# A new order of gating, turnover, convolutions and decays in a state-space loop

**Profile.** One profiled execution on the slowest core, in us unless ns is written; L12 is line 12 of the kernel. 1 busy time (PEld: TensorE's weight loads), 2 busy tenths in 40 slices (PEclk: granted clock), 3 DMA queues, 4 the chain that ended last, 5 costly groups with the idle time before them and its releaser, 6 DMA issues. The chain is left out here.

```text
span 4376.8 us, 48353 instructions
## 1 busy us (share of the span) xinstructions
PE 3666.0 (84%) x16506; PEld 2450.6 (56%) x16506; DVE 2674.7 (61%) x4158; ACT 1850.6 (42%) x2842; POOL 2174.7 (50%) x1142
## 2 busy tenths in 40 slices
PE   6999999974599996888888888888888867189999
PEld 3555555564566663455555555555555557176666
DVE  5444444447711113888988888888888896751111
ACT  3333232311121113666676667677677642022211
POOL 0000000000233331899999999999999980033332
PEclk8999999975599997889999999999999975569999
DMA  1000000033044443000000000000000005114443
GB/s 61 29 29 29 29 29 24 20 106 104 10 102 121 113 98 105 10 6 15 15 15 15 15 15 15 15 15 15 15 15 10 8 11 156 46 23 120 121 121 65
DMA packets 195572, 206.58 MB, mean 47 GB/s; under 512 B 37824, under 2 KB 182080, under 8 KB 195408
## 3 DMA queue, kind: packets, MB, share of 16 engines
q1 hardware_dynamic: 170832, 169.87, 12.6%
q0 software_dynamic: 24576, 34.62, 4.4%
HBM read 153.01 MB, written 51.45 MB: 47 GB/s over the span
## 5 line engine op out<-in xcount | busy, mean ns | idle before, releaser
L1415 POOL TENSOR_TENSOR b_hc<-b_du,b_b_all 128x1024 f32<-128x1024 f32 x512 | 1199.8, 2365 | 137.0 <-PE b_ps_y L1713 123.7
L1549 ACT ACTIVATE b_ps_a<-b_delta,b_a_log 128x512 f32<-128x512 f32 x1024 | 676.8, 688 | 158.0 <-DVE b_hc L1816 152.9
L1816 DVE TENSOR_TENSOR_SCAN b_hc<-b_ps_a,b_carry,b_hc 128x512 f32<-128x512 f32 x512 | 626.7, 1270 | 58.8 <-ACT b_ps_a L1549 42.8
L1816 DVE TENSOR_TENSOR_SCAN b_hc<-b_ps_a,b_hc 128x512 f32<-128x512 f32 x512 | 607.5, 1214 | 63.2 <-ACT b_ps_a L1549 50.3
L1713 PEld LDWEIGHTS b_ps_y<-b_ident,b_hc 128*128 128x128 f32 x4096 | 513.7, 149 | 139.7 <-issue 76.3
L1713 PE MATMUL b_ps_y<-b_ident,b_hc 128*128 128x128 f32 x4096 | 569.3, 285 | 5.7 <-POOL b_hc L1425 5.6
L1831 DVE TENSOR_TENSOR b_hc<-b_hc,b_ps_c 128x1024 f32<-128x1024 f32 x352 | 423.9, 1204 | 79.6 <-PE b_ps_c L1720 77.6
L228 POOL TENSOR_TENSOR a_sq<-a_hs 128x1024 f32<-128x1024 f32 x16 | 30.9, 1932 | 794.8 <-DVE a_hs L496 794.8
L1425 POOL TENSOR_TENSOR b_hc<-b_hc,b_c_some 128x1024 f32<-128x1024 f32 x160 | 377.7, 2360 | 22.0 <-DVE b_carry L1822 19.9
L360 PE MATMUL a_ring<-a_h,a_w_mlp 128*128 128x512 f32 x768 | 349.5, 616 | 0.0
L281 ACT ACTIVATE a_g<-a_ring,a_table 128x512 f32<-128x512 f32 x96 | 66.0, 687 | 467.5 <-PE a_ring L360 467.5
(11 more groups left out here) (386 smaller groups left out, 6163.1 us busy)
## 6 DMA issues: line engine op xcount, KB each, us to landing
f_w<-in_f_w SPq DMA_DIRECT2D x32, 1024.0 KB, 7.9
g_w<-in_f_w SPq DMA_DIRECT2D x32, 1024.0 KB, 7.9
b_xr<-x SPq DMA_DIRECT2D x17, 512.0 KB, 4.4
a_xt<-in_x SPq DMA_DIRECT2D x16, 512.0 KB, 3.8
a_xr<-in_x SPq DMA_DIRECT2D x16, 512.0 KB, 4.6
x<-a_yt SPq DMA_DIRECT2D x16, 512.0 KB, 3.2
f_xt<-x SPq DMA_DIRECT2D x16, 512.0 KB, 4.4
rows_tab<-f_xn SPq DMA_DIRECT2D x16, 512.0 KB, 3.2
```

The costliest lines, as they stand in the source:

```text
L1415: eng.tensor_tensor(hc[:, u % RING], du[:, Hu % 2, 2 * i:2 * i + 2], b_all[:, n].unsqueeze(1).broadcast_to([P, 2, CH]), ALU.mult).then_inc ...
L1549: eng.activation(ps_a[:, q % BANKS], delta[:, H % 2, 2 * i + j], ACT.Exp, scale=a_log[:, 2 * i + j, n:n + 1]).then_inc(a_ready, 1)
L1816: eng.tensor_tensor_scan(h, ps_a[:, (2 * m + j) % BANKS], h, first, ALU.mult, ALU.add).then_inc(scanned, 1)
```

**Starting point.**

| what | value |
|---|---|
| median of 3 runs | 4376.91 us (4375.91 to 4378.45) |
| the profiled execution, and its span | 4378.57 us, 4376.8 us |
| granted TensorE clock, mean of the span | 0.883 |
| GpSimd busy in the span | 2174.7 us (50%) |
| VectorE busy in the span | 2674.7 us (61%) |
| TensorE busy in the span | 3666.0 us (84%) |
| ScalarE busy in the span | 1850.6 us (42%) |

**Reference program.**

```python
def _selective_scan(u, delta, A, Bm, Cm, D):
    dA = jnp.exp(delta[..., None] * A)
    dBu = delta[..., None] * Bm[:, :, None, :] * u[..., None]
    def step(h, inp):
        dA_i, dBu_i, C_i = inp
        h = dA_i * h + dBu_i
        y = jnp.einsum('bdn,bn->bd', h, C_i)
        return (h, y)
    ...
    return y + u * D
x_and_res = x @ W_in
x_in, res = jnp.split(x_and_res, 2, axis=-1)
x_conv = silu(_causal_dw_conv(x_in, conv_w, conv_b))
x_dbl = x_conv @ W_x
dt, Bm, Cm = jnp.split(x_dbl, [DT_RANK, DT_RANK + N_STATE], axis=-1)
delta = jax.nn.softplus(dt @ W_dt + b_dt)
A = -jnp.exp(A_log)
y = _selective_scan(x_conv, delta, A, Bm, Cm, D)
return y * silu(res) @ W_out
```

**Modification.** Five things are done. (1) VectorE issues `gated` ahead of the first scan of its step. (2) In the step of a turn TensorE does its fills first and `add`, with `start_sum`, after them. (3) `start_sum` no longer multiplies by a diagonal matrix of D: ScalarE computes u * D (`times_d`, two activations of 128x512 in each turn), and TensorE transposes it into `ps_y` with the identity. (4) ScalarE reads a convolution out two steps after its first half, and no longer in the very step of its second half. (5) ScalarE computes a step's two decays ahead of that step's reads of `side`.

```diff
@@ -1196,7 +1196,7 @@
              ("delta", 0, 1), ("delta", 1, 1), ("delta", 2, 1), ("delta", 3, 0), ("b", 0, 1), ("b", 1, 0), ("b", 2, 1),
              ("b", 3, 0), ("b", 4, 1), ("b", 5, 0), ("c", 0, 1), ("c", 1, 0), ("c", 2, 1),
              ("gate", 0, 0), ("gate", 1, 1), ("gate", 2, 0), ("gate", 3, 1))
-    READ_AFTER = 1
+    PARTS = {"convolve": 2}
 
     def has(H, s, name, k):
 
@@ -1209,7 +1209,7 @@
         return 0 <= H < NH - 1
 
     def fills_of(H, s):
-        return [(name, k) for name, k, b in FILLS.get(s, ()) if has(H, s, name, k)]
+        return [(name, k) for name, k, b in FILLS.get(s, ()) if 0 <= H and has(H, s, name, k)]
 
     def goal(H, name, k):
 
@@ -1255,7 +1255,6 @@
         a_log = sb("a_log", [P, KI, NS])
         ident = sb("ident", [P, P])
         diag_conv = sb("diag_conv", [P, KI, KC, P])
-        diag_d = sb("diag_d", [P, KI, P])
         pick_i = sb("pick_i", [P, BC], U32)
         pick_r = sb("pick_r", [P, 2], U32)
         pick_f = sb("pick_f", [P, BC])
@@ -1275,6 +1274,7 @@
         tail = sb("tail", [P, KI, PAD])
         soft = xin[:, :, 0:CH]
         xc = sb("xc", [P, 2, KI, CH])
+        xc_d = sb("xc_d", [P, 2, CH])
         sres = sb("sres", [P, 2, TB, DI])
         xd = sb("xd", [P, CH])
         minus_mid = sb("minus_mid", [P, 3 * BC], BF16)
@@ -1305,7 +1305,7 @@
         ln_steps, inv_ready, stats_ready, rows_ready = sem("ln_steps"), sem("inv_ready"), sem("stats_ready"), sem("rows_ready")
         side_done, side_read = [sem("side_done0"), sem("side_done1")], [sem("side_read0"), sem("side_read1")]
         tail_saved = sem("tail_saved")
-        xc_ready, gates_ready = sem("xc_ready"), sem("gates_ready")
+        xc_ready, gates_ready, xc_d_ready = sem("xc_ready"), sem("gates_ready"), sem("xc_d_ready")
         high_ready, dt_ready, mid_left, mid_ready, low_left = sem("high_ready"), sem("dt_ready"), sem("mid_left"), sem("mid_ready"), sem("low_left")
         soft_exp, soft_ready = sem("soft_exp"), sem("soft_ready")
         delta_ready, du_ready = sem("delta_ready"), sem("du_ready")
@@ -1512,6 +1512,17 @@
                 eng.wait_ge(low_left, G + 1)
                 eng.activation(parts[0:3 * BC, G % 2], side[0:3 * BC, b], ACT.Copy).then_inc(side_read[b], 1)
 
+            def times_d(turn):
+
+                G, i = divmod(turn, 2)
+                eng.wait_ge(xc_ready, G + 1)
+                if turn:
+                    eng.wait_ge(added, NS * (turn - 1) + 1)
+                for j in range(2):
+                    c = 2 * i + j
+                    ins = eng.activation(xc_d[:, j], xc[:, G % 2, c], ACT.Copy, scale=tab[:, 2, c:c + 1])
+                ins.then_inc(xc_d_ready, 1)
+
             def soft_exps(G):
                 wait_taken(eng, G, "delta", 2)
                 wait_taken(eng, G, "delta", 3)
@@ -1570,13 +1581,19 @@
                 read_out(0, name, k)
                 if name == "delta" and k == 0:
                     low(0)
+            times_d(0)
             norm_scale(1, OTHER_ROWS)
             norm_rows(1)
             for m in range(LAST + STEPS):
                 H, s = divmod(m, STEPS)
-                for name, k in fills_of(H, s - READ_AFTER):
-                    if name != "xdbl":
-                        read_out(goal(H, name, k), name, k)
+                for q in (2 * m + 3, 2 * m + 4):
+                    if q < 2 * LAST:
+                        decay(q)
+                for ago in (2, 1):
+                    Hf, sf = divmod(m - ago, STEPS)
+                    for name, k in fills_of(Hf, sf):
+                        if name != "xdbl" and PARTS.get(name, 1) == ago:
+                            read_out(goal(Hf, name, k), name, k)
                 if H < NH - 1:
                     if s == 22:
                         high(H + 1)
@@ -1584,15 +1601,13 @@
                         middle(H + 1)
                     if s == 24:
                         low(H + 1)
-                if s == 0 and H >= 1:
-                    for name, k in fills_of(H - 1, STEPS - 1):
-                        read_out(goal(H - 1, name, k), name, k)
-                for q in (2 * m + 3, 2 * m + 4):
-                    if q < 2 * LAST:
-                        decay(q)
+                if H < NH and s == 9:
+                    times_d(2 * H + 1)
                 if H < NH and s == 17:
                     silus(H)
                 if H < NH - 1:
+                    if s == 22:
+                        times_d(2 * H + 2)
                     if s == 26:
                         soft_exps(H + 1)
                     if s == 27:
@@ -1694,11 +1709,11 @@
 
                 H, i = divmod(turn, 2)
                 after(eng, y_read, turn)
-                eng.wait_ge(xc_ready, H + 1)
+                eng.wait_ge(xc_d_ready, turn + 1)
                 for t in range(TB):
                     for j in range(2):
-                        eng.matmul(ps_y[:, t, j * P:j * P + P], xc[:, H % 2, 2 * i + j, t * P:t * P + P], diag_d[:, 2 * i + j],
-                                   start=t % 2 == 0 and j == 0, stop=False, skip_group_check=True)
+                        eng.matmul(ps_y[:, t, j * P:j * P + P], xc_d[:, j, t * P:t * P + P], ident[:, :],
+                                   start=t % 2 == 0 and j == 0, stop=False, is_transpose=True, skip_group_check=True)
 
             def add(m):
 
@@ -1730,7 +1745,8 @@
                     take_off(0, minus_low, mid_ready, low_left)
             for m in range(LAST + STEPS):
                 H, s = divmod(m, STEPS)
-                if 0 <= m - ADD_LAG < LAST:
+                turned = s % NS == ADD_LAG
+                if 0 <= m - ADD_LAG < LAST and not turned:
                     add(m - ADD_LAG)
                 if H < NH - 1:
                     if s == 21:
@@ -1750,6 +1766,8 @@
                         xdbl(G, range(0, KI // 2))
                     else:
                         fill(G, name, k)
+                if 0 <= m - ADD_LAG < LAST and turned:
+                    add(m - ADD_LAG)
                 if m < LAST and not by_pool(m):
                     spread_c(m)
 
@@ -1792,8 +1810,8 @@
             eng.tensor_scalar(pick[:, :], pick_f[:, :], pick_rf[:, 0:1], None, ALU.is_equal).then_inc(setup, 1)
             for c in range(KI):
                 for k in range(KC):
-                    eng.tensor_scalar(diag_conv[:, c, k], ident[:, :], taps[:, c, k:k + 1], None, ALU.mult)
-                eng.tensor_scalar(diag_d[:, c], ident[:, :], tab[:, 2, c:c + 1], None, ALU.mult).then_inc(setup, 1)
+                    ins = eng.tensor_scalar(diag_conv[:, c, k], ident[:, :], taps[:, c, k:k + 1], None, ALU.mult)
+                ins.then_inc(setup, 1)
             eng.tensor_scalar(minus_mid[0:3 * BC, BC:], ident[0:3 * BC, BC:3 * BC], -1.0, None, ALU.mult)
             eng.tensor_scalar(minus_low[0:3 * BC, 2 * BC:], ident[0:3 * BC, 2 * BC:3 * BC], -1.0, None, ALU.mult).then_inc(setup, 1)
             eng.wait_ge(a_exp, 1)
@@ -1842,12 +1860,12 @@
 
             for m in range(LAST + ADD_LAG + 1):
                 H, s = divmod(m, STEPS)
-                if m < LAST:
-                    scan(m, 0)
                 if s == ADD_LAG and H >= 1:
                     gated(2 * H - 1)
                 if s == NS + ADD_LAG and H < NH:
                     gated(2 * H)
+                if m < LAST:
+                    scan(m, 0)
                 if 1 <= m <= LAST and (m - 1) // STEPS % 2 == 0:
                     keep_carry(m - 1)
                 if m < LAST:
```

**Forecast.** The prediction took GpSimd as the fullest engine, stopped mostly by slots of `hc` that TensorE had not freed. Its terms, 43 + 24 - 15 = 52 us won, gave 4325 us, range 4255 to 4395.

**Outcome.** The edit cost 3.6% of the run time.

| kernel | median us | ratio to before, 95% interval |
|---|---|---|
| before | 4377.5 (4375.9 to 4378.5) | |
| after | 4535.7 (4533.4 to 4541.1) | 1.0363 [1.0346, 1.0381] |

The change makes the kernel 158 us slower. The profiled execution of the kernel after has a span of 4531.7 us and a mean granted clock of 0.861. Its lines are numbered anew: L1834 is the scan (L1816 before), L1849 the product with C (L1831), L1735 the spread of C (L1720), L1728 the add (L1713), L1715 the start of the sum (L1700), L1858 the gating (L1840), L1560 the decay (L1549), L1690 and L1676 are fills (L1675 and L1661). L1415, GpSimd's product with B, and the ScalarE lines that read the side banks (L1461 a convolution, L1480 B, L1484 C) keep their numbers.

What follows compares the result with a forecast made beforehand.

Steps and rivals of the forecast that it cites:

- The turn, put at 43 us: Middle turn of each of 16 pieces: gating ahead of the scan saves 1.3 us, sixteen transposes 1.4 us; about 43 us.
- the turn that was put at little: The other turn of a piece: GpSimd has other work there, so it should give little.
- The convolution reads, put at 24 us: ScalarE reading convolutions a step later, behind the decays, removes most of its wait; 1.5 us a piece reaches GpSimd, 24 us.
- The coupling, put at 15 us of loss: Reads behind decays free the side banks later, so TensorE fills them and spreads C later; 15 us taken off.
- The prediction's own rival: Bank reads behind their step's scan: ten steps a piece lose 0.6 us each, 96 us, giving 4406 us; slower, chance 0.24.

**Why the prediction was wrong.**

**The main cause.** The kernel takes 4535.7 us instead of 4377.5 because ScalarE computes a step's two decays ahead of its reads of the two side banks, the PSUM banks that TensorE fills for the next piece. With that order alone put into the kernel before it took 4480.9 us (+104); with that order alone taken out of the changed kernel it took 4342.3 us (-35 against before, -193 against the changed kernel). The second decay of a step overwrites a bank that the step's second scan must have read, so every read of a side bank now stands behind that scan. TensorE needs those reads for its next fills, spreads C only behind the fills, and VectorE needs C before it goes on to the next scan. VectorE's idle time ahead of the products with C rose from 79.6 to 300.8 us, while the idle time ahead of its scans fell from 122.0 to 30.5 us, as they no longer wait for decays (93 us before), and that ahead of the gatings rose by 28 us: 158 us net, the whole difference. Where TensorE spread C ahead of the fills, all else as in the changed kernel, 109 us came back, 60 of them at the turns at the end of a piece; where only the first decay went ahead, 106 us did.

**What bounds the loop.** The prediction started from GpSimd as the fullest engine, 461.7 of 500 us, and valued everything by what reaches GpSimd's wait for free slots, 65 us in 1000. The reading of the trace was right, but it counted waits that were there and not the ring that the change could close. VectorE, at 443.3 of 500 us, was nearly as full, and the loss came through it: GpSimd's waits for slots rose to 130.7 us in 1000 as a result, and with the decays put back behind the reads they were 54.9 us. The Trainium skill (Perfetto Trace Analysis, Identifying the Most-Contended Engine and Optimization Strategy) advises to optimize the engine with the highest occupancy first, and to find what the gaps on it wait for. In the trace before that named GpSimd and TensorE's adds; the gaps that grew most were VectorE's, by 221 us ahead of the products with C.

**The turn, put at 43 us.** The step was that gating ahead of a scan takes off 1.3 us and a cheaper start of the sum 1.4 us, at the turn in the middle of each of 16 pieces, and that the turn at the end of a piece should give little. With the decays put back behind the reads, the other four parts together won 35 us, and GpSimd's wait at a middle turn was all but gone (4.47 us before, 0.22 us then). The size came near, but not by these terms. At the middle turn the earlier gating won nothing: TensorE waited 3.10 us for it in both kernels. The trace of the kernel before shows why:

```profile
2636.70 1.89 ACT L1494 ACTIVATE b_sres<-b_sres 128x2048 f32<-128x2048 f32 x1
2638.68 1.23 DVE L1840 TENSOR_TENSOR b_yg<-b_ps_y,b_sres 128x1024 f32<-128x1024 f32 x1 [0.18 <-issue]
```

ScalarE finished the gates (L1494) at 2638.59 us, 0.1 us ahead of the gating, so the scan of 1.28 us ahead of it was time in which the gating could not have run. Issued earlier, the gating stood and waited for the gates (1.38 us in the kernel with the decays put back, 2.10 us in the changed one). In the changed kernel its order made no difference: put behind the scan again, 4537.7 us against 4535.7. The start of the sum fell from 3.46 to 1.09 us, where the prediction reckoned with 16 transposes in 2.08 us. Partly this is because the 16 records of the old start stood for 8 products, so that there are 8 transposes, and partly because TensorE's granted clock was 0.57 on average in the 3.46 us and 1.00 in the 1.09 us. At 1.00 an old start took 2.05 us, at one turn of the kernel before with the decays ahead alone.

More was won at the turn that was put at little. There the spread of C stands behind the start of the sum, and VectorE waits for C. The start of the sum, the spread and the product with C at the end of a piece, in the kernel before:

```profile
2699.07 3.78 PE L1700 MATMUL b_ps_y<-b_diag_d,b_xc 128*128 128x128 f32 x16 [5.35 <-DVE b_yg L1840]
2704.80 0.38 PE L1720 MATMUL b_ps_c<-b_parts,b_pick 96*128 96x512 bf16 x1
2705.22 1.22 DVE L1831 TENSOR_TENSOR b_hc<-b_hc,b_ps_c 128x1024 f32<-128x1024 f32 x1 [2.72 <-PE b_ps_c L1720]
```

With the decays put back behind the reads and the other four parts kept:

```profile
2683.50 1.97 PE L1715 MATMUL b_ps_y<-b_ident,b_xc_d 128*128 128x128 f32 x8
2686.72 0.38 PE L1735 MATMUL b_ps_c<-b_parts,b_pick 96*128 96x512 bf16 x1
2687.95 1.20 DVE L1849 TENSOR_TENSOR b_hc<-b_hc,b_ps_c 128x1024 f32<-128x1024 f32 x1
```

VectorE's wait, 2.72 us here and 38 us over the 15 turns of this kind, is gone in all of them. Which of the four parts does it wasn't tried singly.

**The convolution reads, put at 24 us.** The prediction said that ScalarE's waits for convolutions, 108.9 us in 1000, would go, and with them VectorE's waits for decays. Both went in the changed kernel. What failed is that this was counted as gain: the time that ScalarE had stood waiting for TensorE, it now stood waiting for VectorE's scans, 295.2 us in 1000 instead of 63.8. And the later read is no gain behind the decays: read a step earlier, all else as changed, the kernel took 4507.7 us, 28 us less.

**The coupling, put at 15 us of loss.** This is the step that failed. The prediction named the right path (banks freed later, fills later, C later, 44.4 us of waits for it already) and took off 15 us as if it were a side effect. It measured 104 us alone, net of the waits for decays that it saves, and 193 us on top of the other parts. The prediction's own rival priced it at 0.6 us in ten steps of a piece, 96 us, close to the 104 us measured alone, and gave a slower kernel a chance of 0.24. The trace before could have priced it: there the read of C in a full step began 0.7 us ahead of the end of the step's second scan, and behind the decays it could not come earlier than a decay, 0.69 us, and another read behind that scan. In the trace after it came 1.3 us behind that scan.

**Two banks in turn.** The Trainium skill (Perfetto Trace Analysis, Matmuls) says that independent groups of matmuls should rotate through PSUM banks, so that reading one out overlaps the filling of the next. The two side banks do rotate, but in the changed kernel a read stood behind a wait for a third engine, and TensorE waited 2.23 us for it in the tenth step of one piece. Where the read-out is held up in this way the overlap is lost; to that extent the trace agrees with the rule.

**What stays open.** With the decays ahead, the other parts cost 55 us instead of winning 35. The later convolution reads are 28 us of that, the order of the gating nothing. Some 22 of the remaining 27 us lie at the turn at the end of a piece: with the decays ahead alone VectorE waits there 2.5 us on average for C, and in the changed kernel 4.0 us. The product with C at one such turn, first with the decays ahead alone, then, with what goes before it, in the changed kernel:

```profile
2758.28 1.22 DVE L1831 TENSOR_TENSOR b_hc<-b_hc,b_ps_c 128x1024 f32<-128x1024 f32 x1 [2.84 <-PE b_ps_c L1720]
```

```profile
2780.04 1.22 DVE L1858 TENSOR_TENSOR b_yg<-b_ps_y,b_sres 128x1024 f32<-128x1024 f32 x1
2784.95 1.07 PE L1690 MATMUL b_side<-b_parts,b_pick 96*128 96x512 bf16 x2 [3.48 <-ACT b_b_all L1480]
2785.82 1.91 PE L1715 MATMUL b_ps_y<-b_ident,b_xc_d 128*128 128x128 f32 x8
2789.90 1.22 DVE L1849 TENSOR_TENSOR b_hc<-b_hc,b_ps_c 128x1024 f32<-128x1024 f32 x1 [4.04 <-PE b_ps_c L1735]
```

In the changed kernel the gating ends at 2781.26 us, but the start of the sum, and with it the adds and the spread of C, comes behind fills that wait 3.48 us for reads, at 2785.82. That points to the new order of fills and adds in the step of a turn, but no run put that order back alone. What the granted clock costs by itself (0.93 in the loop before, 0.90 with the decays ahead alone, 0.88 in the changed kernel) wasn't measured either. It does not explain the loss alone, since the kernel that spread C first won 109 us at 0.88 to 0.89.

**What to carry to other kernels.**

When an engine has two kinds of work in one order, ask of each what it waits for, and put the one whose wait ends last behind the one that others wait for: here, a decay that waits for the newest scan should not stand ahead of a read that frees a bank. A wait that is taken away from one engine is no gain until the ring of engines through it has been followed round once, with a duration at each link; here the ring scan, decay, read, fill, spread, product could be priced from a few rows of one step. Where such a ring can't be opened, it can be cut at another link: moving the spread of C ahead of the fills brought back 109 us here.

**What the runs showed of the hardware.**

A start of the sum by eight multiplications with a diagonal matrix shows as 16 records; eight transposes of the same blocks show as 8 records. Their times can be compared only at one granted clock. The kernel before has the multiplication at 0.50, the lower of the clock's two levels (1.2 GHz of 2.4), and the kernel before with the decays ahead alone has one at 1.00:

```profile
core 0: us, PE busy (x) PEld busy (x) DVE busy (x) ACT busy (x) POOL busy (x), PEclk, DMA share, GB/s
2699.07:2702.85 3.78, 3.78 (x17) 3.78 (x18) 3.42 (x5) 0.69 (x1) 3.78 (x3) 0.50 0.02 4
```

```profile
1895.26:1897.31 2.05, 2.05 (x18) 2.05 (x19) 2.05 (x2) 0.88 (x2) 2.05 (x2) 1.00 0.00 0
```

The eight transposes took 1.97 us at 0.50, in the changed kernel, and 1.09 us at 1.00, in the kernel with the decays put back behind the reads. So they take about half as long at either level, by a factor of 1.9. The Trainium skill (Perfetto Trace Analysis, Transposes) says to do a transpose as a transpose and not as a standard matmul; the trace agrees by this factor here, where the multiplication that went with the transpose moved to ScalarE (two activations, 1.3 us a turn).

The granted clock in the windows view, at the turn in the middle of a piece and a few us later, in the kernel after:

```profile
core 0: us, PE busy (x) PEld busy (x) DVE busy (x) ACT busy (x) POOL busy (x), PEclk, DMA share, GB/s
2719.40:2721.20 1.80, 1.75 (x8) 1.75 (x9) 1.80 (x2) 1.80 (x4) 0.00 (x0) 0.50 0.04 9
2724.00:2728.00 4.00, 4.00 (x14) 1.89 (x13) 3.92 (x5) 1.76 (x3) 3.64 (x2) 1.00 0.00 0
```

TensorE had waited 3.82 us for the gating before the first of these stretches. In the kernel with the decays put back behind the reads it had waited 3.10 us, and the transposes ran at the full clock. But the low clock at a turn is not new: before the change TensorE had waited 3.10 us too, and the start of the sum began at 0.50:

```profile
2639.96:2641.70 1.74, 1.74 (x8) 1.74 (x9) 0.58 (x1) 1.74 (x4) 0.00 (x0) 0.50 0.04 9
```

So the length of the wait just before does not tell by itself at which clock the work behind it runs, and these runs do not show what does.
